# A graph network on one core: the last edge pair cut to its one tile, W3 and W4 taken apart at other times, and the last products in another order

### Which function is being tuned?

```python
def _L1_gnn_ref(x, edge_index, edge_attr, W1, b1, W2, b2, W3, b3, W4, b4, gamma, beta):
    src, dst = edge_index
    edge_feat = concatenate([x[src], x[dst], edge_attr], axis=-1)   # 512 + 512 + 64
    h = mish(edge_feat @ W1 + b1)
    messages = mish(h @ W2 + b2)
    agg = segment_sum(messages, dst, num_segments=1250)
    u = mish(concatenate([x, agg], axis=-1) @ W3 + b3)
    out = u @ W4 + b4
    y = x + out
    return (y - mean(y)) * rsqrt(var(y) + 1e-5) * gamma + beta      # plus the residual outside
```

### Which lines change?

The last pair is worked on as one tile on all engines, and its sum goes to bank 0 instead of the bank it shared with the pair before; VectorE adds the two banks one after the other. GpSimd takes W3's lower half apart in 16 pieces of 128x128, one `hi` or `lo` between the gathers of each pair from 24 to 55. W4 is loaded earlier, into another place; ScalarE makes its high part, GpSimd its low part, before the update. The four update blocks come first and then all ten W4 products, which rotate through four banks instead of two. VectorE's bias additions take two column blocks at once. The layer norm of the first five node tiles makes its shift on VectorE and ScalarE, with the product by gamma on GpSimd. The diff is cut to its core; besides this, `tiles(s)` bounds every instruction of a pair, and the block order of the stored upper half of the update is changed to match.

```diff
+EDGE_TILES = -(-EDGES // P)
+FINAL = EDGE_PAIRS - 1
+assert EDGE_TILES == 2 * FINAL + 1 and FINAL % 2 == 0
...
-        W4, at = sb("w4", [P, KD, DIM], at=iota_at)
-        XWORK_0, at = sb("mish3_work_0", [P, 2, BW], at=at)
+        XWORK_0, _ = sb("mish3_work_0", [P, 2, BW], at=iota_at)
...
-        W4_LO, _ = sb("w4_lo", [P, KD, DIM], F32R, at=iota_at)
-        W4_HI, _ = sb("w4_hi", [P, KD, DIM], F32R, at=agg_at)
-
-        def u_part(o, b):
-            n = BLOCKS * o + b
-            return (UP_0, UP_1, UP_2)[n // 6][:, n % 6, :]
+        U_HI, _ = sb("u_t_hi", [P, KD, NP], F32R, at=agg_at)
+
+        W4, w4_hi_at = sb("w4", [P, KD, DIM], at=h1t_at)
+        W4_LO, _ = sb("w4_lo", [P, KD, DIM], F32R, at=h1t_at)
+        W4_HI, _ = sb("w4_hi", [P, KD, DIM], F32R, at=w4_hi_at)
...
+        FINAL_SEG = BANKS[:, 0, :]
...
+        def tiles(s):
+
+            return min(2, EDGE_TILES - 2 * s) if isinstance(s, int) else 2
...
-            sp.wait_ge(tr_done, TR_AG + 1)
+            sp.wait_ge(z1_done, FINAL)
             sp.dma_start(W4[:, :, :], w4.rearrange("(k p) n -> p k n", p=P)).then_inc(w4_in, 16)
...
+            def w3_piece(n):
+                return slice(None), n * W3_PIECE // DIM, slice(n * W3_PIECE % DIM, n * W3_PIECE % DIM + W3_PIECE)
+
+            def w3_high(n):
+                at = w3_piece(n)
+                pool.wait_ge(w3_in, 16 * KD)
+                nc.gpsimd.tensor_copy(W3B_HI[at[0], at[1], at[2]], WB[at[0], at[1], at[2]]).then_inc(w3_hi, 1)
+
+            def w3_low(n):
+                at = w3_piece(n)
+                pool.wait_ge(w3_hi, n + 1)
+                nc.gpsimd.tensor_tensor(W3B_LO[at[0], at[1], at[2]], WB[at[0], at[1], at[2]],
+                                        W3B_HI[at[0], at[1], at[2]].bitcast(F32), ALU.subtract).then_inc(w3_lo, 1)
+
             for s in range(SLOTS, EDGE_PAIRS):
                 gather_p(s)
                 gather_q(s - 1)
+                if W3_PAIR <= s < W3_PAIR + 2 * W3_PIECES:
+                    n = (s - W3_PAIR) // 2
+                    if (s - W3_PAIR) % 2 == 0:
+                        w3_high(n)
+                    else:
+                        w3_low(n)
             gather_q(EDGE_PAIRS - 1)
 
-            for n in range(KD // 2):
-                c = slice(2 * n, 2 * n + 2)
-                pool.wait_ge(w3_in, 16 * KD)
-                nc.gpsimd.tensor_copy(W3B_HI[:, c, :], WB[:, c, :]).then_inc(w3_hi, 1)
-                pool.wait_ge(w3_hi, n + 1)
-                nc.gpsimd.tensor_tensor(W3B_LO[:, c, :], WB[:, c, :], W3B_HI[:, c, :].bitcast(F32), ALU.subtract).then_inc(w3_lo, 1)
...
+            pool.wait_ge(msg_lo, EDGE_PAIRS)
+            pool.wait_ge(w4_hi, 1)
+            for k in range(KD):
+                nc.gpsimd.tensor_tensor(W4_LO[:, k, :], W4[:, k, :], W4_HI[:, k, :].bitcast(F32), ALU.subtract).then_inc(w4_lo, 1)
...
             def finish(nt):
                 pool.wait_ge(norm_done, nt + 1)
+                if nt < OUT_FIRST:
+                    nc.gpsimd.tensor_tensor(H[:, nt, :], H[:, nt, :], ROWS[:, ROW_GAMMA, :], ALU.mult).then_inc(y_gamma, 1)
+                    pool.wait_ge(y_gamma, nt + 1)
                 nc.gpsimd.tensor_tensor(H[:, nt, :], H[:, nt, :], X[:, nt, :], ALU.add).then_inc(out_ready, 1)
 
-            u_high(0)
-            pool.wait_ge(w4_in, 16)
-            pool.wait_ge(ag_lo, NT)
-            nc.gpsimd.tensor_copy(W4_HI[:, :, :], W4[:, :, :]).then_inc(w4_hi, 1)
-            u_high(1)
-            w4_low(0)
-            w4_low(1)
-            u_high(2)
-            w4_low(2)
-            w4_low(3)
-            u_high(3)
-            u_high(4)
+
+            pool.wait_ge(tr_done, TR_AG + NT)
+            for n in range(6):
...
+                bank = SEG[:, 0, :] if tiles(s) == 2 else FINAL_SEG
+                rows = MSG_ROWS[:2 * tiles(s)]
+                for n, row in enumerate(rows):
+                    mm = pe.matmul(bank, ONEHOT[:, j, n // 2, :], row, start=(j == 0 and n == 0), stop=(last and n == len(rows) - 1))
                 mm.then_inc(seg_done, 1)
...
-                pe.wait_ge(u_lo, UPAIRS * (((nt + 1) * P - 1) // BW + 1))
-                if nt >= 2:
-                    pe.wait_ge(y_moved, nt - 1)
+                if nt >= 4:
+                    pe.wait_ge(y_moved, nt - 3)
                 nodes = slice(nt * P, (nt + 1) * P)
+                last_block = ((nt + 1) * P - 1) // BW
                 for k in range(KD):
+                    if k % 2 == 0:
+                        pe.wait_ge(u_lo, UPAIRS * last_block + k // 2 + 1)
                     for n, (u, w) in enumerate(((U_LO, W4_HI), (U_HI, W4_LO), (U_HI, W4_HI))):
-                        mm = pe.matmul(SEG[:, nt % 2, :], u[:, k, nodes], w[:, k, :],
+                        mm = pe.matmul(BANKS[:, nt % 4, :], u[:, k, nodes], w[:, k, :],
                                        start=(k == 0 and n == 0), stop=(k == KD - 1 and n == 2))
                 mm.then_inc(y_done, 1)
...
+            def u_product(b, q):
+
+
+                pe.wait_ge(ag_lo, -(-(b + 1) * BW // P))
+                if b > 0:
+                    pe.wait_ge(u_bias, UPAIRS * (b - 1) + q + 1)
+                for o in (2 * q, 2 * q + 1):
+                    u_terms(Z2[:, o, 0:BW], W3B_HI, W3B_LO, AG_HI, AG_LO, o, b)
+
+            def ag_t(nt):
                 transpose_node(AGG, nt, ag_lo)
-            for b in range(BLOCKS):
-                needed = -(-(b + 1) * BW // P)
-                if b == 1:
-                    for nt in range(NT // 2, NT):
-                        transpose_node(AGG, nt, ag_lo)
-                pe.wait_ge(ag_lo, needed)
-                for o in range(KD):
-                    if b > 0:
-                        pe.wait_ge(u_bias, KD * (b - 1) + o + 1)
-                    u_terms(Z2[:, o, 0:BW], W3B_HI, W3B_LO, AG_HI, AG_LO, o, b)
-                if b == 1:
-                    pe.wait_ge(w4_lo, KD)
-                for nt in Y_TILES[b]:
-                    y_product(nt)
...
+            act.wait_ge(w4_in, 16)
+            act.wait_ge(z1_done, EDGE_PAIRS)
+            nc.scalar.copy(W4_HI[:, :, :], W4[:, :, :]).then_inc(w4_hi, 1)
+
+            for nt in range(6):
+                ag_high(nt)
+            u_exponential(0)
+            ag_high(6)
+            u_square(0)
+            ag_high(7)
+            u_log(0)
+            ag_high(8)
+            u_inverse(0)
+            ag_high(9)
+            for n in range(1, 6):
+                u_mish(n)
+            y_scale(0)
+            u_mish(6)
+            y_scale(1)
+            u_mish(7)
+            for nt in range(2, NT):
...
+            hi2(FINAL - 1)
+            lo2(FINAL - 1)
+            hots1(FINAL, 0)
+            message(FINAL, 0)
+            more_of(FINAL - 1, 0, EDGE_GROUPS - 2)
+            load_range(1, EDGE_GROUPS - 1)
+            hi2(FINAL)
+            lo2(FINAL)
+            add_group(FINAL - 1, 0, EDGE_GROUPS - 2, SEG[:, 0, :])
+            add_group(FINAL, 1, EDGE_GROUPS - 1, FINAL_SEG)
+            more_of(FINAL, 1, EDGE_GROUPS)
+            wait_extras()
             dve.wait_ge(agg_done, SUMS1 + EDGE_GROUPS)
...
+            for nt in range(6):
+                ag_low(nt)
+            u_start(0)
+            u_bound(0)
+            ag_low(6)
+            u_start(1)
+            u_bound(1)
+            for nt in range(7, NT):
+                ag_low(nt)
             u_start(2)
-            u_low(0)
-            u_end(1)
             u_start(3)
-            u_low(1)
-            for b in range(1, BLOCKS):
-                for nt in Y_TILES[b]:
-                    if nt == Y_TILES[b][0]:
-                        u_end(2 * b)
-                    elif nt == Y_TILES[b][1]:
-                        u_low(2 * b)
-                        u_end(2 * b + 1)
-                    y_rows(nt)
-                u_low(2 * b + 1)
-                for n in range(2 * b + 2, 2 * b + 4):
-                    if n < UPAIRS * BLOCKS:
-                        u_start(n)
-            for nt in Y_TILES[BLOCKS]:
+            for n in range(4):
+                u_end(n)
+                u_bound(n + 2)
+                u_start(n + 4)
+                u_low(n)
+            y_rows(0)
+            y_rows(1)
+            u_end(4)
+            u_bound(6)
+            y_rows(2)
+            u_low(4)
+            u_end(5)
+            u_bound(7)
+            y_rows(3)
+            u_low(5)
+            u_end(6)
+            y_rows(4)
+            u_low(6)
+            y_rows(5)
+            u_end(7)
+            u_low(7)
+            for nt in range(6, NT):
```

More of the change, by code:

```diff
@@ L323, in gnn_kernel @@
             ("y_done", "y_moved", "gamma_done", "log_var", "rstd_ready"))
+        y_mean, y_shift, y_gamma = (sem(n) for n in ("y_mean_negated", "y_shift_made", "y_times_gamma"))
         out_ready, out_last, out_stored = (sem(n) for n in ("out_ready", "out_last", "out_stored"))
@@ L370, in gnn_kernel @@
         OUT_LAST = NT - 2
```

(128 more changed lines are left out.)

102 lines of the change are left out of this document (52 added, 50 removed).

### What does the profiler show before the change?

The page is one execution under the profiler, slowest core; times in us unless marked ns, Lnnn a source line. Parts: engine busy times, 40 slices in busy tenths (PEclk is TensorE's granted clock), DMA queues, the critical chain, the costliest instruction groups (busy, mean ns, idle before and its releaser), DMA issues. The chain is left out here.

```text
span 1225.1 us, 18549 instructions
## 1 busy us (share of the span) xinstructions
PE 1106.1 (90%) x5788; PEld 927.7 (76%) x5789; DVE 928.9 (76%) x1542; ACT 899.6 (73%) x1128; POOL 635.4 (52%) x504
## 2 busy tenths in 40 slices
PE   2665998989798979999999999999999999998796
PEld 0112887989687968888888888888888888876684
DVE  8997686452547058888888888888888888898666
ACT  7963462552440369999999999999999999986533
POOL 5776204000214367767676767677666767650223
PEclk9555999989898989999999999999999999999888
DMA  2005601030125366666666666666666666630101
GB/s 100 1 1 103 139 1 69 1 112 1 43 89 187 60 142 155 149 134 137 133 137 133 143 132 139 134 140 135 133 137 141 137 132 137 133 61 1 35 18 67
DMA packets 61310, 121.87 MB, mean 99 GB/s; under 512 B 7883, under 2 KB 18380, under 8 KB 61142
## 3 DMA queue, kind: packets, MB, share of 16 engines
q0 software_dynamic: 38272, 88.10, 35.1%
q1 hardware_dynamic: 22998, 33.28, 7.9%
HBM read 108.30 MB, written 7.80 MB: 95 GB/s over the span
## 5 line engine op out<-in xcount | busy, mean ns | idle before, releaser
L508 POOL DMA_INDIRECT gather_pq<-q_table,dst x158 | 304.8, 1929 | 63.4 <-issue 47.9
L500 POOL DMA_INDIRECT gather_pq<-p_table,src x158 | 172.9, 1094 | 190.7 <-PE banks L785 141.0
L800 PE MATMUL banks<-w_lo,h_hi 128*128 128x512 f32 x632 | 246.3, 390 | 0.0
L801 PE MATMUL banks<-w_hi,h_hi 128*128 128x512 f32 x632 | 246.1, 389 | 0.0
L805 PE MATMUL banks<-w_hi,h_lo 128*128 128x512 f32 x632 | 169.9, 391 | 0.0
L1609 DVE SCALAR_TENSOR_TENSOR h_full<-mish_work,banks 128x512 f32<-128x512 f32 x158 | 101.5, 684 | 53.2 <-ACT mish_work L1081 50.6
L801 PEld LDWEIGHTS banks<-w_hi,h_hi 128*128 128x128 f32 x632 | 118.8, 188 | 25.7
L805 PEld LDWEIGHTS banks<-w_hi,h_lo 128*128 128x128 f32 x632 | 118.5, 188 | 24.9 <-DVE h_lo L1622 0.4
L800 PEld LDWEIGHTS banks<-w_lo,h_hi 128*128 128x128 f32 x632 | 119.0, 188 | 22.2
L1069 ACT ACTIVATE mish_work<-banks 128x1024 f32<-128x1024 f32 x79 | 81.0, 1026 | 32.0 <-PE banks L785 32.0
L1632 DVE SCALAR_TENSOR_TENSOR message<-mish_work,banks 128x1024 f32<-128x1024 f32 x79 | 96.5, 1222 | 10.5 <-ACT mish_work L1099 2.5
(11 more groups left out here) (225 smaller groups left out, 2755.1 us busy)
## 6 DMA issues: line engine op xcount, KB each, us to landing
edge_attr<-in_edge_attr_t SPq DMA_DIRECT2D x79, 128.0 KB
x_nodes<-h_hi POOLq DMA_DIRECT2D x10, 256.0 KB, 8.3
x_nodes<-h_lo POOLq DMA_DIRECT2D x10, 256.0 KB, 8.1
p_table<-p_stage SPq DMA_DIRECT2D x10, 256.0 KB, 2.0
q_table<-agg_nodes SPq DMA_DIRECT2D x10, 256.0 KB
gather_pq<-p_table,src POOLq DMA_INDIRECT x158
gather_pq<-q_table,dst POOLq DMA_INDIRECT x158
x_nodes<-in_x SPq DMA_DIRECT2D x3, 768.0 KB, 6.2
```

What stands on the lines that cost most here:

```text
L500: nc.gpsimd.indirect_dma_start(GP[:, 2 * j + k, :], None, p_tab[:, :], bass.IndirectOffsetOnAxis(ap=SRC[:, 2 * s + k:2 * s + k + 1], axis= ...
L508: nc.gpsimd.indirect_dma_start(GP[:, 2 * j + k, :], None, q_tab[:, :], bass.IndirectOffsetOnAxis(ap=DST[:, 2 * s + k:2 * s + k + 1], axis= ...
L800: pe.matmul(at, H_HI[:, j, c, e], W2_LO[:, c, :], start=False, stop=False)
L801: pe.matmul(at, H_HI[:, j, c, e], W2_HI[:, c, :], start=False, stop=False)
```

### What were the times without the change?

| what | value |
|---|---|
| median of three runs | 1227.71 us (1227.21 to 1228.04) |
| the profiled execution | 1227.31 us, span 1225.1 us |
| busy share of the span | TensorE 90%, VectorE 76%, ScalarE 73%, GpSimd 52% |

### Faster or slower?

Run time went down by 1.5%.

The changed kernel took 1209.15 us (median of four runs, 1206.76 to 1211.98) against 1227.88 us before, a ratio of 0.9849 with a 95% interval of 0.9820 to 0.9878. The profiled execution took 1206.78 us, its span is 1204.7 us. The four runs lie in two pairs, near 1206.8 and near 1211.8, so that the median is the middle between two times and no run took it; what separates the pairs is not shown.

The account below looks back on a forecast made before the run. TensorE was taken to bound the edge loop, with a serial stretch behind it waiting in turns for VectorE, ScalarE and GpSimd. Sum: 1227.7 - 6 - 13 + 1.5 - 1, about 1209 us, range 1202 to 1218.

Parts of the forecast that it names:

- The last pair: End of the edge loop: leaving out the padding tile and giving the sum its own bank saves an estimated 6 us.
- The update: Node update, first transpose to end: W4 ready before and four blocks back to back save 13 us, less 1 to 2.
- TensorE's waits for VectorE between the ten tiles: Ten W4 tiles after the blocks: VectorE, finishing blocks 2 and 3 between rows, holds them up 4 to 5 us.
- last row, normalisation and store: End of the kernel: these come at about 75 us after the first transpose.
- The 1 to 2 us set aside for GpSimd beside VectorE: Node update: 1 to 2 us off the 13 us saving, for GpSimd's extra work beside VectorE and a falling clock.
- W3: Edge loop: taking W3 apart costs perhaps 3 us at its end; in 32 pieces the work returns inside, net gain 1 us.
- The rival of 1240 us: Edge loop: each of 32 pieces holds VectorE or the gathers up 1 us, 32 against 19 saved; chance of slower 0.03.

### Why the prediction of 1209 us was right, and where its terms were off

The main cause of the gain is a wait at the end of the kernel that is gone, and work on padding that is gone. The first: TensorE no longer waits 8 us for GpSimd's low parts of W4 during the node update. With the products in their old order and W4 late, that wait was 8.1 us and the stretch from the first transpose to the end took 86.4 us; with the old order and W4 early it took 78.5 us. The second: the last edge pair, of which half was padding, leaves 6.4 us sooner; with both tiles worked on again 4.9 us came back. Taking W3 apart elsewhere adds 2.6 us. The three stretches, 9.7 + 6.4 + 2.6, make 18.7 us of the 20.4 us between the two profiled spans; nearly all of the rest, 1.65 us, lies ahead of the edge loop, in code that the change leaves alone.

- **The last pair, forecast 6 us: right.** 6.4 us were measured from ScalarE's first activation of pair 77 (of pairs 0 to 78) to the first transpose. The forecast let a part of the work that is left out be hidden behind the pair before, and so it was: of the 3.9 us of products that it counted only 1.4 us came through, because ScalarE then waited for VectorE's message of that pair; with the shorter activations, message steps and sum the work is worth 4.9 us. The remaining 1.5 us are VectorE's additions of the pair before. They stood between the last message and its high part, 1.6 us, and a bank of its own for the last sum lets them stand behind. This is read from the traces; no run had it alone.
- **The update, forecast 13 us less 1 to 2: too much, 9.7 measured.** The blocks end as forecast: 35.25 us behind the first transpose, against "about 35". TensorE's waits for VectorE between the ten tiles were forecast as 4 to 5 us and were 5.2. The mis-sized term is the end: last row, normalisation and store were put at 75 us behind the first transpose. The last VectorE instruction ended at 1201.40, which is 74.8 us, and the span went on for 3.3 us with the store: 78.1 us. Before the change it went on for 2.7 us, so this was there to be read. The 1 to 2 us set aside for GpSimd beside VectorE show within the 74.8 us: VectorE's last rows were drawn out beside GpSimd's additions, by 1.2 us in the two instructions here, which take 0.75 us by themselves.

```profile
1195.40 1.14 DVE L1829 SCALAR_TENSOR_TENSOR h_nodes<-h_nodes,ln_mean_var,rows 128x512 f32<-128x512 f32 x1
1196.66 1.55 DVE L1835 SCALAR_TENSOR_TENSOR h_nodes<-h_nodes,rstd,x_nodes 128x512 f32<-128x512 f32 x1
```

```profile
1193.13 6.21 POOL L580 TENSOR_TENSOR h_nodes<-h_nodes,x_nodes 128x512 f32<-128x512 f32 x4
```

- **Which part of the update's change gains: the prediction credited early W4 and the new order together, and they are two remedies for one wait.** With early W4 the new order adds 0.3 us, hardly more than the scatter. With late W4 the new order alone brings 86.4 down to 81.3 us. The four banks, the additions by two, gamma on GpSimd and the earlier load of W4 together leave 87.8 - 86.4 = 1.4 us: 0.7 us less of waiting for VectorE's low parts (4.9 instead of 5.6), and 0.6 us in the first W4 products (7.61 instead of 8.18), where the granted clock was low in both (0.66 and 0.54 in the ten microseconds around their start).
- **W3, forecast 3 us of cost of which 2 return in the loop, net 1: mis-sized.** The cost at the end of the loop was 2.6 us, close; what returned in the loop was nothing. From ScalarE's first activation of pair 0 to that of pair 74, where all 32 pieces lie, it took 639.09 us against 639.15 before, and 639.12 us with the pieces taken out again. With the work put back behind the last gather the loop lost 4.7 us in one step. The rival of 1240 us, each piece holding the path up by 1 us, falls by the same numbers.
- **The sum came out by compensation:** 1.6 us too little for W3 and 0.4 for the last pair against 1.8 us too much for the update (11.5 forecast, 9.7 measured). That the median came to 1209.15 us is luck beyond this: it lies halfway between two pairs of runs, 2.4 us from either, and the profiled execution was 1.65 us ahead by the start of the edge loop, for which the forecast had nothing.

The mechanism of the W3 cost is seen in one pair of instructions, in the run with the W3 work put back behind the last gather. GpSimd subtracted from 1081.80 to 1084.53, VectorE's cast of 0.69 us was open from 1082.20 to 1085.09. It ended as if it had started at 1084.40, within 0.13 us of the end of the subtraction. The Trainium skill's page "SBUF — State Buffer", section "Who interferes with whom", says that VectorE and GpSimd share a pair of SBUF ports, that a VectorE cast can take it, and that whichever issues first has it for the whole instruction. This trace agrees: the subtraction was first, and the cast went through only behind it. The cast before, 2.63 instead of 0.69 us, was drawn out in the same way beside GpSimd's cast, but it is shown as begun 0.44 us before that, while a gather still ran; who was first can't be read from it, as spans on GpSimd are rough.

One number stays open. The changed kernel ran twice near 1206.8 and twice near 1211.8 us, and only one of the faster was profiled. The other profiles show two places that wander: the edge loop began between 429.65 and 434.21 us in the profiles of the changed kernel and its six variants (431.30 before), with the same code ahead of it, and the first half block of the update ran at 1.2 GHz for some microseconds longer in three of them (granted clock 0.61 to 0.65 in the same five microseconds, where the changed kernel had 1.00), which cost 1.9 to 2.1 us. Both together would make 5 us or more; that they are what separates the pairs is not shown.

### What carries over to other kernels?

Find the wait behind a tail before reordering it: here making an operand ready early and giving TensorE other work first each removed the same 8 us wait (the second but for 0.9 us), and both together were worth 0.3 us more than the first alone. Work for GpSimd that reads SBUF can be had for nothing in a busy loop: 32 small instructions spread over 32 steps cost nothing that shows, and the same work in four long instructions behind the last gather cost 2.6 to 4.7 us, with VectorE busy for 89% of the loop's time. Whether the size of the pieces or their place does it was not taken apart. Look for padding in the last trip of a loop, where little follows that hides it: half a pair was worth 4.9 us, where a whole step takes 8.67.

### What did the runs show of the hardware that was not expected?

The small pieces are long on GpSimd for their size. The lines of the changed kernel give the shortest, median and longest duration in ns:

```profile
L543 POOL CAST w_hi<-weights_b x16: 1848/1934/1943, 607.7 to 867.8; 128x128 fp32r<-128x128 f32 x16
```

```profile
L548 POOL TENSOR_TENSOR w_lo<-weights_b,w_hi x16: 1406/1424/1502, 615.6 to 875.8; 128x128 fp32r<-128x128 f32 x16
```

A cast of 128 columns is shown with 1.93 us between the gathers, one of 1024 columns behind the gathers took 1.04 us in the kernel before. Spans on GpSimd are rough, and these begin while the gather before is still drawn as running, so the excess may be queueing, which is not shown; it cost the loop nothing.

Code that the change does not touch moved by microseconds. In the table products ahead of the loop GpSimd subtracts 128x2048 beside VectorE's additions. Before, that fell so that VectorE's timeline had

```profile
381.51 5.03 DVE L1598 TENSOR_TENSOR h_nodes<-h_nodes,rows 128x512 f32<-128x512 f32 x1
```

and TensorE waited:

```profile
387.30 0.76 PE L737 MATMUL banks<-w_hi,h_t_lo 128*128 128x512 f32 x1 [3.43 <-DVE agg_nodes L1596]
```

After, the lengthened additions were others, and the wait of TensorE was shorter:

```profile
381.16 2.53 DVE L1665 TENSOR_TENSOR h_nodes<-h_nodes,rows 128x512 f32<-128x512 f32 x1
...
384.21 4.49 DVE L1664 TENSOR_TENSOR x_nodes<-x_nodes,rows 128x512 f32<-128x512 f32 x1
```

```profile
390.05 0.47 PE L759 MATMUL banks<-w_hi,h_t_lo 128*128 128x512 f32 x1 [1.98 <-DVE agg_nodes L1663]
```

The granted clock from 380 to 390 us was 1.00 instead of 0.82. The changed kernel was 1.48 us late at 338 us and 1.65 us early at the start of the loop; one profile of each shows this, and starts of up to 434.21 us in the variants show how far it wanders.
